# Expert tiles in turn over the experts, batch 0's and the last batches' work beside the later tiles, and two biases moved in attention a

### Which function is being tuned?

```python
x = x + attn_a(layernorm(x))     # kt_v = k^T v per head, softmax, q @ kt_v, @ w_out + b_out, + residual
x = x + ffn(layernorm(x))        # below
x = x + attn_b(layernorm(x))     # 16 heads of 8, causal softmax, @ Wo^T
x = x + ffn(layernorm(x))

def ffn(x):                      # 4096 tokens, 8 experts, the best 2 of each token
    topk_vals, topk_idx = top_k(x @ Wr.T + br, 2)
    topk_w = softmax(topk_vals)
    for e in range(8):
        cw = sum(topk_w * (topk_idx == e))
        out += cw * (gelu(x @ W1[e].T + b1[e]) @ W2[e].T + b2[e])
    z = out + x
    return layernorm(z) * ln_w + ln_b
```

### Which lines change?

- The list of tiles takes the experts in turn: the first tile of each expert, then the second of each, and so on. Its computation is new and uses two small products (`tile_list`).
- In the first layer, batch 0's combine, norms, keys, queries and values are put between the tiles 20 to 38 on all engines; its results are read back after the scatters of the first 16 tiles. The steps of attention b start at 0 instead of -16, and the work for the following batches stands one or two steps later in each batch.
- In the second layer, batch 0's last combine and norm, and batch 1's combine, stand between the tiles 20 to 38; their results are read back after 16 and 32 tiles.
- The tiles' transposes all use bank 4 (4 and 5 in turn before); the gelu outputs lie in `scratch` (in `yl` before); two of the six buffers of tile results lie in `z` (four before).
- In attention a, the keys' and values' bias comes ahead of the sum for x1 on VectorE, and the output bias is added to the residual on VectorE instead of by a product with a row of ones on TensorE.

```diff
+EARLY = (2 * E, 4 * E)
...
-        y_ = [z[:, k // 2, 2 * (k % 2):2 * (k % 2) + 2, :] for k in range(4)]
-        y_ += [piece(TS).rearrange("p (c d) -> p c d", c=C) for _ in range(NY - 4)]
+        y_ = [z[:, 1, 2 * k:2 * k + 2, :] for k in range(2)]
+        y_ += [piece(TS).rearrange("p (c d) -> p c d", c=C) for _ in range(NY - 2)]
...
-        B_STEPS = range(-NH, NH * (B + 1) + 7)
+        B_STEPS = range(NH * (B + 1) + 9)
# GpSimd, experts(layer)
                     y_scatter(layer * NT + n)
                     if 2 <= n < 2 + B:
                         bias_x(layer * B + n - 2)
+                    if n == 22:
+                        rstd("z", layer * B)
+                    if layer == 0:
+                        if n == 25:
+                            affine(0)
+                        if n == 27:
+                            rstd("l2", 0)
+                    elif n == 28:
+                        last_affine(0)
# DMA queue
                 for n in range(first + NX, first + NT):
                     load_tile(n)
+                    if n - first == 22 and layer == 0:
+                        load_y(0)
+                    if n - first == 22 and layer == 1:
+                        load_last(0)
...
+            def load_y(b):
+                if b < 2:
+                    scattered_back(EARLY[0] if b == 0 else NT)
...
             experts(0)
-            load_y(0, 0)
-            load_y(0, 1)
             sp.wait_ge(S["kq_consts"], 64)
+            store_kq(0)
+            for g in range(NG):
+                load_kq(0, g)
+            load_y(1)
+            load_y(2)
+            fill(1, 0)
# ScalarE, experts(layer)
                     gelus(n)
+                    if layer == 0:
+                        if n == 32:
+                            misc_copy(hT2[:, :], bank[5], "t2_turned", "t2_copied", 0)
+                        if n == 34:
+                            misc_copy(k_hi, bank[5], "k_mm", "k_hi", 0)
+                        if n == 37:
+                            misc_copy(q_hi, bank[5], "q_mm", "q_hi", 0)
+                        if n == 38:
+                            v_copy(0, bank[5])
+                    elif n - first == 27:
+                        last_norm(0)
# VectorE
+            def residual_bias(n):
+                ve.wait_ge(S["r_scaled"], at("r_scaled", n, T))
+                nc.vector.tensor_tensor(r_[n % 2], r_[n % 2], bout[:, None, :].to_broadcast([P, T, D]), ALU.add
+                                        ).then_inc(S["r_biased"], 1)
...
+            def first_batch(n):
+                if n in (20, 21):
+                    combine(0, n - 20)
+                if n == 22:
+                    z_stats(0)
+                if n == 24:
+                    norm("z", z[:, 0, :, :], z[:, 0, :, :], 0)
+                if n == 27:
+                    ve.wait_ge(S["z_affine"], at("z_affine", 0, 2))
+                    stats("l2", X[:, 0, :, :], 0, 1e-5)
+                if n == 29:
+                    norm("l2", nrm2, X[:, 0, :, :], 0)
+                if n == 34:
+                    low_part(k_lo, bank[5], k_hi, "k", 0)
+                if n == 37:
+                    low_part(q_lo, bank[5], q_hi, "q", 0)
+
+            def last_batches(n):
+                if n in (20, 21):
+                    last_combine(0, n - 20)
+                if n == 22:
+                    last_stats(0)
+                if n == 25:
+                    last_shift(0)
+                if n in (36, 37):
+                    last_combine(1, n - 36)
+                if n == 38:
+                    last_stats(1)
...
             for i in A_STEPS:
+                if 0 <= i - 1 < B:
+                    kv_bias(i - 1)
                 if 0 <= i - 2 < B:
                     x1_sum(i - 2)
                     ve.wait_ge(S["x1_done"], at("x1_done", i - 2, 1))
                     stats("l1", X[:, i - 2, :, :], i - 2, 1e-5)
-                if 0 <= i - 1 < B:
-                    kv_bias(i - 1)
+                if i == 3:
+                    table_consts()
...
                 if i + 1 < B:
                     first_stats(i + 1)
+                if 0 <= i - 1 < B:
+                    residual_bias(i - 1)
...
-            for i in range(B):
-                last_combine(i)
-                if i > 0:
-                    last_shift(i - 1)
+            for i in range(2, B):
+                last_shift(i - 1)
+                for c in range(2):
+                    last_combine(i, c)
+                last_stats(i)
# TensorE
-                nc.tensor.matmul(bank[6][:, :], ones_f[0:1, :], bout[0:1, None, :].to_broadcast([1, T, D]), start=False,
-                                 stop=True, skip_group_check=True).then_inc(S["lin_out"], 1)
+                ins.then_inc(S["lin_out"], 1)
...
+            def tile_list(layer):
+                pe.wait_ge(S["table_const"], 5)
+                pe.wait_ge(S["table"], at("table", layer, 7))
+                nc.tensor.matmul(bank[4][:, 0:NT], e_mat[:, :], here[:, :], start=True, stop=True, skip_group_check=True)
+                nc.tensor.matmul(bank[4][:, 64:64 + NT], b_mat[:, :], here[:, :], start=True, stop=True,
+                                 skip_group_check=True).then_inc(S["listed"], 1)
...
-                free(4 + n % 2, ("xT_copied", n, 1))
+                free(4, ("xT_copied", n, 1))
...
                     down(n)
+                    if layer == 0:
+                        if n == 30:
+                            pe.wait_ge(S["l2_normed"], at("l2_normed", 0, T))
+                            turn(nrm2, 5, "t2_turned", 0, ("t2_copied", 0, 1))
+                        if n == 32:
+                            project(wk, 0, 5, "k_mm", ("k_lo", 0, 1))
+                        if n == 35:
+                            project(wq, 0, 5, "q_mm", ("q_lo", 0, 1))
+                        if n == 38:
+                            project_v(0, 5)
```

More of the change, by code:

```diff
@@ L29 @@
 RS = NTOK + TS
+NSTEP = NTOK // TS
+NOT = 1000.0
 SPARE = 4
@@ L91, in build @@
         region = sb("region", [P, E])
-        steps = sb("steps", [P, E, 2 * NTOK // TS // 2])
-        upto = sb("upto", [P, E, E])
-        tile_no = sb("tile_no", [P, NT, E])
+        steps = sb("steps", [P, E, NSTEP])
+        own = sb("own", [P, 2, E])
+        tile_no = sb("tile_no", [P, NT])
+        row_no, e_col, t_col, b_col = (sb(k, [P, 1]) for k in ("row_no", "e_col", "t_col", "b_col"))
+        e_mat, b_mat = sb("e_mat", [P, P], BF16), sb("b_mat", [P, P], BF16)
         minus_half = sb("minus_half", [P, 2 * T])
@@ L124, in build @@
         hT2 = sb("hT2", [P, L])
-        oT = sb("oT", [P, L])
-        oT2 = sb("oT2", [P, L])
-        o = sb("o", [P, T, D])
+        scratch = sb("scratch", [P, 4, L])
+        o = scratch[:, 0, :].rearrange("p (t d) -> p t d", t=T)
+        oT, oT2, hT = (scratch[:, k, :] for k in (1, 2, 3))
         yl = sb("yl", [P, 2, 2, T, D])
         z = sb("z", [P, 2, T, D])
-        hT = sb("hT", [P, L])
         pad_rows = sb("pad_rows", [P, PADS, C, RW])
@@ L162, in build @@
         yl_last += [piece(2 * T * D).rearrange("p (c t d) -> p c t d", c=2, t=T) for _ in range(NL - 2)]
-        z_last = [z[:, k, :, :] for k in range(2)] + [tiles(D) for _ in range(B - 2)]
-        g_ = [yl[:, k, :, :, :].rearrange("p c t d -> p (c t d)").rearrange("p (f s) -> p f s", f=FT) for k in range(2)]
+        z_last = [z[:, 0, :, :], nrm2[:, :, :], z[:, 1, :, :]] + [tiles(D) for _ in range(B - 3)]
+        g_ = [scratch[:, 2 * k:2 * k + 2, :].rearrange("p k n -> p (k n)").rearrange("p (f s) -> p f s", f=FT)
+              for k in range(2)]
         def probs(h, lo, hi):
@@ L190, in build @@
         slot = sb("slot", [P, 2, T, 2], U32)
-        count = sb("count", [P, E])
-        over = sb("over", [P, E, 2 * NTOK // TS // 2])
+        over = sb("over", [P, E, NSTEP])
         n_tiles = sb("n_tiles", [P, E])
-        sums = sb("sums", [P, E, E])
-        last_t, first_t, origin = sb("last_t", [P, E]), sb("first_t", [P, E]), sb("origin", [P, E])
-        from_t, until_t = sb("from_t", [P, NT, E]), sb("until_t", [P, NT, E])
+        terms = sb("terms", [P, 3, E])
+        pos = sb("pos", [P, 1])
+        here = sb("here", [P, NT], BF16)
         of_e = sb("of_e", [P, NT])
-        base_f = sb("base_f", [P, NT])
         base_i, of_i = sb("base_i", [P, NT], U32), sb("of_i", [P, NT], U32)
@@ L267, in build @@
         sem("counted", 1)
-        sem("table", 21)
+        sem("table", 13)
+        sem("listed", 1)
+        sem("table_const", 5)
         sem("xs_turned", 1)
@@ L431, in setup_tables @@
             def setup_tables():
[L432 to L435, removed]
+                count_up(steps[:, :, :], [[0, E], [TS, NSTEP]], 0, 0)
+                const(nc.gpsimd.memset(own[:, 0, :], 1.0))
+                keep(own[:, 0, :], ALU.is_ge, 0.0, -NSTEP, [[-NSTEP, E]], 1)
+                const(nc.gpsimd.memset(own[:, 1, :], -NOT))
+                keep(own[:, 1, :], ALU.is_ge, 0.0, 0, [[-NSTEP, E]], 1)
```

(100 more changed lines are left out.)

90 lines of the change are left out of this document (42 added, 48 removed).

### What did one profiled run look like?

How to read it: one execution, slowest core, us unless ns; L and a number is a source line. 1 busy time by engine, 2 the same in 40 slices (tenths; PEclk the granted TensorE clock), 3 DMA queues, 4 the chain that set the end, 5 groups by cost and what they waited for, 6 DMA issues and landing times.

```text
span 1081.4 us, 18781 instructions
## 1 busy us (share of the span) xinstructions
PE 812.7 (75%) x5486; PEld 629.8 (58%) x5486; DVE 614.8 (57%) x2806; ACT 426.1 (39%) x908; POOL 410.7 (38%) x417
## 2 busy tenths in 40 slices
PE   2686750999994389888889798988998269999800
PEld 1454530999994156565656565655665259999800
DVE  3556562342222397778796978787875414222276
ACT  2232210444441135555545464555565024444313
POOL 6445566475553110104031221304021418554545
PEclk9866755999998569999999999999999679999955
DMA  2557913677773342425234160515260157777452
GB/s 61 180 160 228 302 35 120 185 237 234 226 224 114 129 146 88 150 73 162 92 115 143 59 194 26 181 57 169 69 181 6 30 183 233 227 232 232 142 158 78
DMA packets 113829, 158.54 MB, mean 147 GB/s; under 512 B 12672, under 2 KB 84352, under 8 KB 113728
## 3 DMA queue, kind: packets, MB, share of 16 engines
q1 hardware_dynamic: 93408, 92.27, 27.3%
q10 hardware_dynamic: 11232, 46.17, 14.5%
q0 software_dynamic: 9088, 18.89, 4.9%
HBM read 84.83 MB, written 72.45 MB: 145 GB/s over the span
## 4 chain that ended last, share of the span: by engine, by line
PE 57%; DVE 26%; issue 7%; DMA 4%; POOL 3%; ACT 1%; SPq 1%; DVEq 0%; ACTq 0%; POOLq 0%
PE bank L1301 13%; PE bank L1292 13%; DVE masked L1063 8%; PE bank L1363 7%; PE bank L1336 5%; PE bank L1348 4%; PE bank L1209 3%; PE bank L1217 2%; POOL xg L363 2%; DVE arena L1023 2%; PE bank L1283 2%; DVE l_st L797 2%; DVE z L1007 2%; PE bank L1320 2%; DVE H L813 1%
## 5 line engine op out<-in xcount | busy, mean ns | idle before, releaser
L658 ACT ACTIVATE arena<-bank 128x512 f32<-128x512 f32 (+1 forms) x392 | 204.1, 528 | 183.1 <-PE bank L1352 147.0
L1063 DVE CUSTOM_DVE_ANT_0 masked<-bank,mask 128x512 bf16<-128x512 f32 (+3 forms) x512 | 223.3, 488 | 74.1 <-PE bank L1336 73.8
L1336 PE MATMUL bank<-k_alone,q_stack 128*128 128x512 f32 (+3 forms) x512 | 176.7, 388 | 59.3 <-DVE hmax L1063 42.1
L658 ACT ACTIVATE yl<-bank,arena 128x256 f32<-128x256 f32 x312 | 123.1, 475 | 159.9 <-PE bank L1292 159.8
L363 POOL DMA_INDIRECT xg<-H,slot x128 | 124.6, 973 | 91.2 <-DVE slot L903 54.5
L1301 PEld LDWEIGHTS bank<-arena,yl 128*128 128x128 f32 x1248 | 151.3, 192 | 3.9
L1301 PE MATMUL bank<-arena,yl 128*128 128x128 f32 x1248 | 151.6, 275 | 0.0
L1348 PE MATMUL bank<-q_stack,k_alone 128*128 128x512 f32 (+3 forms) x512 | 149.4, 333 | 2.3 <-ACT arena L658 2.3
L1292 PE MATMUL bank<-arena 128*128 128x256 f32 x624 | 151.0, 386 | 0.0
L372 POOL DMA_INDIRECT yg<-z,dest x104 | 100.1, 963 | 108.2 <-DVE dest L977 88.2
L1336 PEld LDWEIGHTS bank<-k_alone,q_stack 128*128 128x128 f32 x512 | 91.3, 199 | 84.3 <-DVE hmax L1063 70.8
(11 more groups left out here) (185 smaller groups left out, 1050.1 us busy)
## 6 DMA issues: line engine op xcount, KB each, us to landing
arena<-in_experts ACTq DMA_DIRECT2D x78, 578.0 KB
xg<-pad_rows SPq DMA_DIRECT2D x34, 1056.0 KB, 8.5
arena<-xg SPq DMA_DIRECT2D x78, 132.0 KB
q_stack<-q_rows SPq DMA_DIRECT2D x32, 256.0 KB, 2.6
k_alone<-k_rows SPq DMA_DIRECT2D x128, 64.0 KB, 2.4
yl<-yg SPq DMA_DIRECT2D x24, 256.0 KB, 4.5
k_rows<-parts SPq DMA_DIRECT2D x24, 256.0 KB, 2.6
q_rows<-parts SPq DMA_DIRECT2D x24, 256.0 KB, 2.3
```

The source lines that it names most:

```text
L658: return nc.scalar.activation(out_, in_, fn, **kw).then_inc(S[name], 1)
L1063: nc.vector.tensor_tensor_reduce(out=masked[:, done[0] % 2, 0:m], in0=src[:, c:c + m], in1=mask[:, L - m:L], scale=1.0, scalar=NEG, op0=AL ...
L1336: ins = nc.tensor.matmul(bank[(3 * h + u) % 2][:, c0:c0 + (qt + 1) * P], q_stack[:, n % RK, qt * P:(qt + 1) * P], k_alone[:, n % RK, h % 4 ...
```

### What were the times without the change?

| what | value |
| --- | --- |
| median of three runs | 1085.79 us (1082.63 to 1087.63) |
| profiled execution, its own time | 1083.12 us |
| its span in the profile | 1081.4 us |
| TensorE busy | 812.7 us (75%) |
| VectorE busy | 614.8 us (57%) |
| ScalarE busy | 426.1 us (39%) |
| GpSimd busy | 410.7 us (38%) |
| mean granted TensorE clock | 0.883 of full speed |

### Faster or slower?

New time over old: 0.961, so faster.

The change makes the kernel faster: 1042.68 us (median of four runs, 1039.77 to 1047.89) against 1086.01 us before (1082.63 to 1087.63). The ratio is 0.961, with a 95% interval from 0.956 to 0.966.

The account below looks back on a forecast made before the run. The prediction took the time as a sum of successive stages, changed at three borders: 15 + 26 + 8 = 49 us off 1085.8, about 1037 us, between 1022 and 1055; faster 0.96, same 0.02, slower 0.02.

Parts of the forecast that it names:

- 15 in attention a: Attention a: both bias moves shorten each step's loop between VectorE and TensorE; 17.5 us worked out, 15 us counted.
- 26 between the expert tiles and attention b: Last tile's bias to first logits: batch 0's chain runs beside the tiles; 26 us gained of 35.9.
- 8 at the end: End of the kernel: two batches of eight are combined during the tiles, one quick and one slow; 8 us gained.
- 5.5 us of reload: Before attention b: storing and reloading the low half of q, 7.4 us, last tile hides about 2; 5.5 us stay.
- 4 us more of TensorE's work in the tiles: First layer's tiles: TensorE's extra work for batch 0, 4 us, taken off the gain before attention b.
- 8 x 1.06: Attention a: the output projection's bias product, 1.06 us, goes away for eight batches.
- 7 x 1.29: Attention a: keys' and values' bias, 1.29 us, moves into VectorE's waiting time ahead of the sum in seven steps.
- The list of tiles: Ahead of the tiles: the new table of tiles is worth nothing, since the scatters end behind it.
- The forecast's way to a slower time: Expert tiles: one transpose bank and VectorE's and GpSimd's added work stretch all 78 tiles by 1 us, 1115 us; slower 0.02.

### Why the time came out near the forecast, and which step missed

The kernel went from 1086.0 to 1042.7 us (ratio 0.961, 0.956 to 0.966): 43.3 us gained. The forecast was 49 us, from 1085.8 to about 1037, as a sum of three terms: 15 in attention a, 26 between the expert tiles and attention b, 8 at the end. The first two hold in size. The third does not: the end became 1.8 us longer, and this is the main reason why 43 and not 49 us were gained. That the sum still came near is in part luck, since the two parts of the first term missed in opposite directions. The measured parts are 16.0 + 25.0 - 1.8 = 39.2 us; 2.6 more lie ahead of the second layer's tiles, behind the last scatter of a token row, where nothing was forecast and the cause stays open, and the rest is within the spread of the runs.

**The main cause of the gain** is that batch 0's combine, norms, keys and queries left the path between the last tile and the first logits. That stretch fell from 35.9 to 5.2 us. With this work alone put back behind the tiles, the kernel took 1067.7 us, 25.0 more than with the change. The forecast's 26 us were worked out from 5.5 us of reload that stay (5.2 measured) and 4 us more of TensorE's work in the tiles (3.3 measured). It had not seen that batch 1's results come too late for attention b now: VectorE waits 1.96 us for them, as the DMA queue reads them back only behind its 20 loads of batch 0's keys and queries (9.2 us of issuing), and attention b is 2.6 us longer than in the kernel with batch 0's work put back, at the same granted clock of 0.96.

**Attention a** was forecast at 15 us, by 8 x 1.06 for the output bias's product and 7 x 1.29 for the bias that left the loop, less something. The two moves alone, on the kernel before, took it to 1069.2 us: 16.0 us. The total holds, its parts do not. The bias ahead of the sum alone made 11.7 us instead of 9.0. Beside the bias itself, TensorE's granted clock rose, from 0.70 to 0.78 in the mean of four steps, and in every second step the products for keys and values took 2.30 us instead of 3.4. The output bias made 4.3 us instead of 8.5. Two reasons are shown: in the first step, GpSimd's constants (a 3.5 us fill among them) end last, so that the product's end there is worth nothing, and in the five steps behind it the products for keys and values were 1.8 us slower than with the bias ahead of the sum alone. How long attention a takes also differs between executions of the same code: in three traces with the code of the change, the tiles start at 167.1, 174.5 and 175.1 us, with a granted clock of 0.87 in four steps of the first and of 0.80 in the other two. So 16 us is a figure with several microseconds of room.

**The end** was forecast at 8 us, since two batches of eight are combined during the tiles, so that two distances from one batch's first combine to the next one's go, one of 3.8 us and one of 4.8. Measured, the stretch from the last bias to the end grew from 57.4 to 59.2 us. The step that failed is the one which took off these two batches and left the distances between the other six as they were. All five grew by 2.28 us, four of them from 4.83 to 7.11. The diff has, besides the two batches, one more change there: VectorE's scaled mean of batch i-1 stands ahead of the combine of batch i, and no longer behind its statistics. The scaled mean needs the reciprocal of the standard deviation, which GpSimd computes as a power and which had run beside the next combine; now VectorE waits for it, 1.13 us. Then the operation on 128x4 elements takes 1.22 us instead of 0.16, where GpSimd's product of 1.26 us has started 0.06 us earlier. The sum is 1.13 + 1.06 = 2.19 of the 2.28 us between 4.83 and 7.11. (One of a batch's two combines takes 2.14 us instead of 1.13 in both orders, so that cancels.) With nothing but that line put back behind the statistics, the kernel took 1031.5 us, 11.2 us less than the change as it was made. In the traces the five distances give 5 x 2.28 = 11.4 us, and the whole stretch to the end 10.5: it was then 48.7 us, 8.7 under the one before. So the 8 us were there, and the order took them away again.

The list of tiles was forecast as worth nothing, as the scatters of the token rows end behind it. That holds: from the last sum for x1 to the first tile are 38.3 us before and 38.5 after, and in the second layer the new list is ready at 823.7 us while the last scatter ends at 831.3. The forecast's way to a slower time, each of the 78 tiles longer by 1 us, did not come: with batch 0's work between them the first layer's tiles took 152.4 us and the second layer's, with the last batches' work, 150.3, against 149.2 in both before. With turns over the experts and one bank, but no work between them, the first layer's took 148.7.

### What carries over to other kernels?

When a diff shortens a loop by moving work out of it, read the order of what is left in the loop as well: a line that moved two places on one engine can put another engine's answer back on the path, and here it cost 10.5 us at the end, more than the 8.7 that the two batches had brought. Put other work between the question to a second engine and the use of its answer. And where TensorE's granted clock changes within a loop, a term that leaves the loop can be worth more or less than its own length (here 11.7 us for 9.0, and 4.3 for 8.5), and the same code can differ from one execution to the next (by 7.4 us here), so give such a sum a range.

### What did the runs show of the hardware?

VectorE's operations with two inputs in SBUF took longer beside GpSimd's products and sums of 128x512: the scaled mean, 0.16 us alone, took 1.22 us where it started 0.06 us after a GpSimd product of 1.26 us, and ended just after it. Four combines, 1.13 us otherwise, took 2.13 to 2.14 us beside such an operation. Beside GpSimd's small power, on 128x4 elements, the combines stayed at 1.13 and the power took 1.14 us instead of 1.02. The statistics, with one input, took 0.87 us beside GpSimd's sum as without. The Trainium skill, SBUF — State Buffer, "Who interferes with whom", says that a VectorE instruction with two SBUF inputs contends with a GpSimd instruction that reads SBUF, and that one with at most one SBUF input, outside the two-port modes, does not; the rows here agree. Here an operation on four elements in a partition became over seven times as long.

TensorE's granted clock in attention a lies between its two levels, 1.2 and 2.4 GHz, as the mean of stretches at either: it was 0.52 in one step's products for keys and values and 0.77 in the next one's. Its mean over four steps went from 0.70 to 0.78 of the higher level when VectorE's bias was moved, with 204 and 205 products and nearly the same idle time of TensorE, 18.4 and 17.4 us; with one and the same code it was 0.80 in one execution and 0.87 in another. In attention b, the profile of the kernel after had a mean of 0.96 where the one before had 0.98, with as many products, and TensorE was busy for 4.0 us more of the 6.1 us that this stage took longer; that the change lowered this clock is not shown, since the code of before had 0.97 in another trace.
